# GpSimd adds the first sequence's x1 itself, and VectorE multiplies q by its decay for the second sequence's pairs

### Which function is being tuned?

```python
x = x + _L0_attn_ref(_layernorm(x), past_kv, W_qkv, gn_weight, gn_bias)   # this sum is x1
x = x + _L0_ffn_ref(_layernorm(x), Wq, Wkv, Ws, Wd, Wo)

# _L0_attn_ref
ret = jnp.einsum('bhtd,bhsd->bhts', q, k) * decay      # decay = gamma ** (t - s), zero above the diagonal
inner = jnp.einsum('bhts,bhsd->bhtd', ret, v)
cross = jnp.einsum('bhtd,hde->bhte', q, past_kv) * inner_decay
r = inner + cross
...
mu, var = mean and variance of r over each sequence
yn = (r - mu) * jax.lax.rsqrt(var + EPS) * gn_weight + gn_bias

# _L0_ffn_ref: sigmoid gates with a top-3-of-5 choice of experts, q5, k5, v5 projections,
# softmax attention per head, and the output rows through Wo
```

### Which lines change?

GpSimd gets `x_plus_products`, which adds `tmp` to x for the first sequence's 16 tiles in two halves of 512 columns, right after the two operations that make its inputs; VectorE keeps this sum for the second sequence only. VectorE gets `decayed_q`, which makes `qg` for passes 8 to 15, one block of 512 at a time, at four places of its queue; GpSimd keeps this for passes 0 to 7. A new semaphore `qv` counts VectorE's blocks, and TensorE and the DMA queue that loads the decay tables wait for both counts.

```diff
+        def qg_done(eng, q, n):
+            eng.wait_ge(s["qg"], min(q * 4 + n, NP * 4))
+            if q >= NP:
+                eng.wait_ge(s["qv"], (q - NP) * 4 + n)
...
# sync, ret(q)
-                        sy.wait_ge(s["qg"], q * 4)
+                        qg_done(sy, q - 1, 4)
...
# GpSimd, ret(q)
-                for blk in range(4):
+                for blk in range(4 if q < NP else 0):
...
# GpSimd, prep(b)
+                def x_plus_products(m):
+                    n = 32 + m
+                    g.wait_ge(s["xb"], 2 * (m + 1))
+                    g.wait_ge(s["tm"], 2 * (m + 1))
+                    for c0 in (0, 512):
+                        ins = g.tensor_tensor(out=xs[n % 3][:, c0:c0 + 512], in0=xs[n % 3][:, c0:c0 + 512],
+                                              in1=tmp[:, c0:c0 + 512], op=OP.add)
+                    ins.then_inc(s["x1"], 1)
...
                 if b == 0:
                     products(0)
+                    x_plus_products(0)
...
                     if t + 1 < NT:
                         x_plus_bias(m + 1)
+                        if b == 0:
+                            x_plus_products(m + 1)
...
# TensorE, outputs(g)
-                    te.wait_ge(s["qg"], q * 4 + g + 1)
+                    qg_done(te, q, g + 1)
...
# VectorE, ret(q)
+                def decayed_q(blk):
+                    if q < NP:
+                        return
+                    if blk == 0:
+                        v.wait_ge(s[f"dg{q % 2}"], 32 * (q // 2 + 1))
+                        v.wait_ge(s["qk"], q * 8 + 8)
+                    v.wait_ge(s["ro"], (q - 1) * 4 + blk + 1)
+                    c0 = blk * 512
+                    v.tensor_tensor(out=qg[:, c0:c0 + 512].rearrange("p (c t) -> p c t", c=4),
+                                    in0=qB[q % 2][:, c0:c0 + 512].rearrange("p (c t) -> p c t", c=4),
+                                    in1=gq[q % 2].ap().unsqueeze(1).to_broadcast([128, 4, 128]),
+                                    op=OP.mult).then_inc(s["qv"], 1)
...
                 recurrence(0, 8)
                 yield
                 scores(1)
+                decayed_q(0)
                 yield
                 recurrence(8, 15)
+                decayed_q(1)
                 yield
                 out_stats(0)
                 scores(2)
                 yield
+                decayed_q(2)
                 yield
                 out_stats(1)
                 scores(3)
+                decayed_q(3)
...
# VectorE, prep(b)
-                    if t < NT:
+                    if b and t < NT:
                         v.wait_ge(s["tm"], 2 * (m + 1))
                         v.wait_ge(s["xb"], 2 * (m + 1))
                         v.tensor_tensor(out=xs[n % 3][:, :], in0=xs[n % 3][:, :], in1=tmp[:, :],
```

### What does the profiler show before the change?

One profiled execution on the slowest core, in us unless ns is written; L12 is line 12 of the kernel. 1 busy time (PEld: TensorE's weight loads), 2 busy tenths in 40 slices (PEclk: granted clock), 3 DMA queues, 4 the chain that ended last, 5 costly groups with the idle time before them and its releaser, 6 DMA issues.

```text
span 1740.1 us, 50748 instructions; the slowest of 8 cores (1734.3 to 1740.1 us)
## 1 busy us (share of the span) xinstructions
PE 1674.0 (96%) x17789; PEld 1041.5 (60%) x17789; DVE 1037.0 (60%) x2117; ACT 998.8 (57%) x1819; POOL 915.4 (53%) x1164
## 2 busy tenths in 40 slices
PE   4999999999999999999999999999999999999988
PEld 2656656675666666665666666656656555556454
DVE  7575655677875544555555544556665666653467
ACT  4544545666620177766767655555664554665674
POOL 2133124768656777777777645445454444433332
PEclk9999999999999999999999999999999999999999
DMA  9899976999952455456544213222233232320637
GB/s 235 126 169 178 173 121 114 195 228 223 199 102 46 74 118 106 110 117 128 122 95 102 58 19 59 44 39 40 48 67 85 55 67 59 65 64 26 210 101 222
DMA packets 268281, 191.84 MB, mean 110 GB/s; under 512 B 201730, under 2 KB 242820, under 8 KB 268036
## 3 DMA queue, kind: packets, MB, share of 16 engines
q1 hardware_dynamic: 228132, 143.63, 36.6%
q0 software_dynamic: 39904, 44.96, 18.0%
HBM read 152.24 MB, written 41.94 MB: 112 GB/s over the span
## 4 chain that ended last, share of the span: by engine, by line
PE 87%; DVE 5%; issue 3%; ACT 2%; SPq 1%; DMA 1%; DVEq 0%; POOL 0%; ACTq 0%; POOLq 0%
PE PJ L1025 47%; PE PJ L903 12%; PE U L1083 7%; PE PJ L912 6%; PE S L1070 4%; PE RB L1070 3%; PE PJ L1093 2%; DVE prod L1376 1%; PE S L928 1%; PE RB L940 1%; PE PJ L1121 1%; ACT P L1720 1%; DMA gnbB<-gnb 1%; DVE zs L1474 1%; SPq L421 1%
## 5 line engine op out<-in xcount | busy, mean ns | idle before, releaser
L1025 PE MATMUL PJ<-wF,xn 128*128 128x512 bf16 (+3 forms) x6144 | 907.8, 300 | 11.9 <-DVE prod L1376 8.2
L1025 PEld LDWEIGHTS PJ<-wF,xn 128*128 128x128 bf16 x6144 | 513.4, 98 | 342.6 <-issue 96.0
L1376 DVE TENSOR_TENSOR prod<-PJ,gatesf 128x512 bf16<-128x512 f32 (+3 forms) x768 | 349.1, 486 | 490.8 <-PE PJ L1025 487.7
L1720 ACT ACTIVATE P<-S,bias 128x512 bf16<-128x512 f32 x512 | 323.8, 683 | 405.7 <-PE S L1070 402.2
L758 POOL TENSOR_TENSOR acc<-prod 128x256 f32<-128x256 bf16 x192 | 131.4, 684 | 398.9 <-DVE prod L1376 397.5
L903 PE MATMUL PJ<-xn,wB 128*128 128x512 bf16 x1024 | 242.3, 382 | 0.0
L1083 PEld LDWEIGHTS U<-va,P 128*128 128x128 bf16 x4096 | 155.9, 98 | 40.9 <-issue 10.7
L1720 ACT ACTIVATE P<-PJ,bias 128x512 bf16<-128x512 f32 x256 | 178.5, 697 | 0.0
L1720 ACT ACTIVATE P<-RB,bias 128x512 bf16<-128x512 f32 x256 | 176.2, 688 | 0.0
L1083 PE MATMUL U<-va,P 128*128 128x65 bf16 x4096 | 168.2, 194 | 0.9 <-DVE oall L1440 0.9
L761 POOL TENSOR_TENSOR acc<-acc 128x256 f32<-128x256 f32 x192 | 141.3, 736 | 27.5
(11 more groups left out here) (125 smaller groups left out, 2051.3 us busy)
## 6 DMA issues: line engine op xcount, KB each, us to landing
xs<-x SPq DMA_DIRECT2D x51, 512.0 KB, 4.9
wF<-Wkv POOLq DMA_DIRECT2D x32, 640.0 KB, 8.7
x1d<-xs SPq DMA_DIRECT2D x32, 512.0 KB, 5.5
wB<-Wqkv POOLq DMA_DIRECT2D x48, 256.0 KB, 9.0
wF<-Wq POOLq DMA_DIRECT2D x16, 640.0 KB, 8.7
x1s<-x1d SPq DMA_DIRECT2D x17, 512.0 KB, 5.5
x1e<-x1d SPq DMA_DIRECT2D x15, 512.0 KB, 5.4
y<-x1s SPq DMA_DIRECT2D x15, 512.0 KB, 4.1
```

The lines of the kernel that those rows point to most:

```text
L1025: mm = te.matmul(ps[:, o:o + c1 - c0], xn[b][:, a * T + t * 128:a * T + (t + 1) * 128], wF[kind][:, a * 640 + c0:a * 640 + c1], start=(a = ...
L1376: v.tensor_tensor(out=prod[gc % 3][:, i % 2 * 640 + c0:i % 2 * 640 + c1].rearrange("p (e j) -> p e j", j=64), in0=ps[:, o:o + c1 - c0].rea ...
L1720: sc.activation(out=P[f % 4][hh][:, :], in_=SR[(2 * k + hh) % 4][:, :], func=AF.Exp, bias=bias[:, b0 + hh:b0 + hh + 1], scale=0.125).then_ ...
```

### How fast was the old version?

| | us |
|---|---|
| median of 3 runs | 1799.78 (1744.44 to 1876.64) |
| the profiled execution | 1741.98 |
| its span | 1740.1 |
| PE busy | 1674.0 (96%) |
| DVE busy | 1037.0 (60%) |
| ACT busy | 998.8 (57%) |
| POOL busy | 915.4 (53%) |

### Did it help?

Slower: a run takes 0.91% more time than it did.

The changed kernel takes 1760.91 us as the median of 5 runs; against the kernel before it is slower by a ratio of 1.0091, with a 95% interval of 1.0076 to 1.0106, which on 1744 us is 13 to 18 us. The profiled execution took 1758.96 us with a span of 1757.4 us.

The account below looks back on a forecast made before the run. The prediction took TensorE to bound the kernel where the change acts. From 1742 us it took off 4 us of TensorE's waits and added 2 us of new waits, giving 1740 us, with a range of 1731 to 1804.

Parts of the forecast that it names:

- no change beyond 2%: Whole kernel: time within 2% of before, chance 0.92; faster by over 2% 0.03, slower by over 2% 0.05.
- the small sum: Whole kernel: 1742 us, less 4 us of TensorE's waits, plus 2 us of new waits, gives 1740 us.
- TensorE bounds the kernel there, and that nothing taken away was on the path: Where the change acts: TensorE 96% busy, idle about 15 us from 280 to 530 us; no wait names the removed work.
- the new waits of the first two groups cost some 2 us: Eight passes: first group's outputs wait for a 0.68 us multiplication behind second group's scores, second group's behind the recurrence; some 2 us.
- the multiplication takes 0.68 us: VectorE's decayed q: 32 multiplications, each estimated at the masked scores' 0.68 us, 22 us in all.
- GpSimd's additions cost about 1.08 us, 34 us in all: GpSimd's x1 sum: 32 additions of 512 columns, read from the bias addition at 1.08 us; 34 us or a little more.
- VectorE would no longer stand for GpSimd, and 4 us of TensorE's waits would come back: VectorE's queue: 11.7 us standstill ahead of the sums goes, ScalarE copies RB sooner, perhaps 4 of TensorE's 13.4 us return.
- the loads match, so the order is all that counts: GpSimd loses 38 us, gets 34; VectorE loses 21 us and 11.7 us of standing, gets 22: same load, only order left.
- The slower way that the forecast named: Decayed q late behind VectorE's gate work and recurrence: TensorE held 1.2 us in 32 groups, 1780 us; over 2% slower 0.05.

### Why was the prediction wrong?

The forecast was 1740 us, 2 us less than before, with no change beyond 2% as by far the likeliest. The kernel became slower by a ratio of 1.0091 [1.0076, 1.0106], 13 to 18 us. It stayed within 2%, and the time lies in the range given, but the direction of the small sum was wrong.

The retention of the second sequence runs in eight passes of four groups. For each group VectorE multiplies the scores by the decay mask, two instructions, and TensorE then makes the group's outputs from these masked scores and from one block of q times its decay, the decayed q. TensorE's waits below are those from 278 to 545 us, where both parts of the change act.

**Main cause.** In each of the eight passes VectorE now makes the first block of the decayed q behind the second group's masked scores, and TensorE, which wants the first group's outputs right then, stands for it: 16.5 us in eight waits, where it had stood 6.3 us for ScalarE's copy of the running states (now 1.8). GpSimd, which made this block before, had done so without one wait of TensorE's. Giving the decayed q back to GpSimd, and leaving the x1 sum moved, brought the ratio from 1.0091 to 1.0017 [1.0006, 1.0028]. Moving only that one multiplication ahead in VectorE's queue brought it to 1.0048 [1.0031, 1.0065]; putting a second one beside it, with the first group made to wait for both, raised it to 1.0185 [1.0168, 1.0202], with 25.8 us of waits.

**That TensorE bounds the kernel there, and that nothing taken away was on the path: right.** Its waits were 15.7 us in all, and none named the x1 sum or the old decayed q. With nothing to win from what is removed, only what is added could count.

**That the new waits of the first two groups cost some 2 us: the step that failed.** The cause was named, a 0.68 us multiplication behind the scores in eight passes, but even by its own numbers that is 8 x 0.68 = 5.4 us for the first groups alone, not 2. The eight multiplications took 10.9 us, and the waits 16.5 us, 2.06 us each in the mean: they also hold the tail of the masked scores ahead of it (1.27 us for two). Of those 16.5 us, 4.5 us had been waits for the states before, which leaves 12 us net, close to the length of the multiplications. The second group, also forecast to wait, did not in the slowest core.

**That the multiplication takes 0.68 us: right alone, wrong beside GpSimd.** The median was 0.684 us, the mean 0.944, the longest 2.60. The 0.68 us had been read from the masked scores, which have the same shape but read one input from PSUM. With its second input taken from PSUM the multiplication took 0.676 to 0.681 us in all eight first blocks while GpSimd worked as before. The Trainium skill, in "SBUF — State Buffer", section "Who interferes with whom", says that a VectorE instruction with two inputs in SBUF contends with a GpSimd instruction that reads SBUF, and that the port pair the two share is an exclusive lock. The trace agrees: the 2.60 us one ended 0.61 us after GpSimd's pair of instructions. With the x1 sum back on VectorE the eight first blocks took 5.6 us and not 10.9, and the waits for the decayed q were 10.7 us; that kernel ran at 1749.06 and 1750.07 us. With the second input in PSUM the waits at the first blocks were 10.7 us as well.

**That GpSimd's additions cost about 1.08 us, 34 us in all: too small.** They took 1.294 us, 40.8 us in all. The row read for it has a broadcast column as its second input; the sum reads two full float32 tensors. Alone this costs little: with only the x1 sum moved the kernel took 1.0017 of before.

**That VectorE would no longer stand for GpSimd, and 4 us of TensorE's waits would come back: wrong.** VectorE stood 14.4 us for GpSimd, at the statistics that need x1, in place of 11.4 us at the sum. A consumer of x1 one instruction later in the same queue inherits the wait. TensorE's wait for ScalarE to copy the group before out of its PSUM bank stayed at 7.4 us for 7.1.

**That the loads match, so the order is all that counts: right in kind.** VectorE's busy time rose by 2.4 us and GpSimd's by 6.8 us over the whole kernel, and neither figure explains 17 us. Order and contention did.

**The slower way that the forecast named was of the right kind, at the wrong place and size.** It had the decayed q come late behind VectorE's gate work and recurrence and hold TensorE by 1.2 us in each of 32 groups, 38 us in all. Only the first group of each pass waited for its block, eight times 2.06 us, behind the masked scores; the later blocks were in time.

**What was left out: the clock.** Behind one wait of 2.67 us the granted clock of TensorE was 0.63 and 0.95 in two slices of 4 us, 1.7 us lost. Over the eight cores of the profiled executions the mean clock is 0.9974 before and 0.9944 after, 5.3 us more lost over the span; with 13.0 us more of waits that makes 18.3 us, for a mean span 18.2 us longer. With two multiplications in the place of one the clock was 0.9885 and cost 15.8 us more than before.

**What the two halves cost together.** By the mean span over all eight cores the x1 sum moved alone costs 3.8 us, the decayed q moved alone 8.4 us, and both 18.4 us, 6.2 us more than their sum. Taking the second input of the first blocks from PSUM gives back 7.0 us. So GpSimd's hold on the first blocks explains this surplus, half as waits and half as clock. By the slowest core alone, which the ratios use, that kernel is at 1.0070 [1.0049, 1.0092] and its interval overlaps with that of the change.

**What stays open.** The decayed q moved alone was compared in two executions only. Why the clock falls behind some of these waits and not behind others of the same length was not settled.

### What carries over to other kernels?

When work moves from one engine to another, equal busy time says nothing: look at which instruction of the critical engine comes due just behind the new place, and count the whole instruction for every pass in which it does, plus what the work ahead of it already uses of that slack. An operation on the critical chain should sit where the chain has time for it: one instruction of each pass moved ahead in the queue gave back about half of this loss. Read a duration from a row with the same sources, not only the same shape; two SBUF inputs beside a busy GpSimd took up to 2.60 us where one SBUF and one PSUM input took 0.68. And where a change is small against the scatter of the slowest core, compare the mean over all cores as well: it showed the 7 us of the PSUM input where the slowest core left intervals that overlap.

### What did the runs show of the hardware?

- A VectorE multiplication of 128x512 with both inputs in SBUF took 0.67 to 0.69 us in all 116 cases, over the eight cores of the changed kernel, in which no GpSimd instruction was running at its start. When one was, it took from 0.68 to 2.62 us. With one input in PSUM: 0.676 to 0.681 us in eight of eight.
- In the cases of 1.95 and 2.60 us it began inside the first instruction of the pair of GpSimd instructions that make `lo` and ended 0.6 us after the second. In a case of 0.96 us it began inside the first of the pair that adds the bias to x and ended before the second did. So it can be let in between two, but not always.
- It goes the other way as well: GpSimd's next pair, which makes `tmp`, took 3.14 us behind the 2.60 us multiplication, where the pair took 2.04 us in the kernel before in its quiet cases. The bias pair of the 0.96 us case took 2.50 us.
- On the slowest core TensorE's clock fell to its lower level behind four of the eight waits for the decayed q, those of 2.07, 2.67, 2.71 and 2.88 us, and lost about 1.7 us each time, on top of the wait. Behind the waits of 1.86 and 2.02 us it stayed at its full level. The length of the wait does not decide this alone: in the same execution core 3 kept its full clock behind a wait of 2.75 us, and core 6 behind waits of 2.07, 2.52 and 2.66 us.
